# Adding a tile's weighted values over the nine taps on TensorE instead of VectorE

## The chip, the cores and the metric

The kernel runs on one core of a Trainium2 chip. The metric is the time of one execution in microseconds (us), as the device measures it; the median of three runs is given. A profile of one more execution is read beside it; its times count from the start of its span. Engine names in it: PE is TensorE's matmul, PEld its weight load, DVE is VectorE, ACT ScalarE, POOL GpSimd, SP SyncE. L358 is line 358 of the kernel before.

## The reference, cut to what matters

Four images of 32 x 32 tokens with 64 channels pass through three layers: a deformable convolution attention, a full attention over the 1024 tokens of an image, and a mixture of eight experts with the two best kept. The change is in the first layer. Its core, for each token n and each of four groups g of 16 channels:

```python
out = gather(y0, x0) * (1 - wy_) * (1 - wx_) + gather(y0, x0 + 1) * (1 - wy_) * wx_ \
    + gather(y0 + 1, x0) * wy_ * (1 - wx_) + gather(y0 + 1, x0 + 1) * wy_ * wx_
...
attn = jax.nn.softmax(jnp.einsum('bgnc,bgckn->bgnk', qf, ks_), axis=-1)
out = jnp.einsum('bgnk,bgckn->bgnc', attn, vs_)
```

Every token looks at nine taps (k), each tap is read at a position between four pixels (the corners), and the softmax runs over the nine taps. So an output channel is a sum over 9 taps x 4 corners of a gathered value times one weight.

## The kernel before, in words

**Tiles.** Each image is eight tiles of 128 tokens (T = 8), a token to a partition; the 32 tiles are numbered t = 8 b + tile. For each image a table of pixel neighbourhoods lies in HBM: one row holds the four corners' keys and values of one group at one pixel.

**Gathering.** GpSimd gathers for a tile one row per token for each of the 36 pairs of group and tap (L357 to L361): 36 indirect DMAs in image 0, 32 in the others, where the last tap of each group comes ready made from TensorE (`whole_taps`, four taps per image, one after the other; `whole` on VectorE weights its parts). The rows land in one of two halves of `nbr`, tile t in half t % 2. GpSimd starts tile t + 2 when VectorE has written that half's indices (`fill`, L1146, at the end of `attend` of tile t).

**Sampling a tile** is `attend` on VectorE (L1149 to L1196): wait for the gather, multiply keys by the query (L1166), add over channels (L1169), a few small steps to the softmax with one exponential on ScalarE (L487), weights of taps and corners (L1185), multiply the values (L1187) into `prod`, 36 x 4 x 16 values a token, and add them over taps and corners (L1189) into `otok`. After an image's eighth tile VectorE signals `stage2_done`, for which TensorE's `project` waits (L830).

**Order of the work.** All five engines run programs written out by hand and wait on semaphores; each works strictly in its written order. VectorE's order is `turn0` to `turn3` and `tail` (L1327 to L1402): in `turn0` it samples image 0 while the tables of images 1 and 2 are made (`first_stage` on TensorE; `statistics`, `split_queries`, `query_tokens`, `positions` on VectorE) and the whole taps of images 1 and 2; in `turn1` image 1, with the table of image 3 and attention and experts of image 0; in `turn2` image 2 with attention of image 1 and the whole taps of image 3; in `turn3` image 3 with attention of image 2; `tail` is attention and experts of image 3. ScalarE's order has the exponential of tile 4 and of tile 9 behind the second half of a table's copies (L590 and L591, L606 and L607). In attention, `maxima` reduces sixteen score tiles per head (L1245) from two banks that TensorE fills in turn (`scores`, L884); in head 0 TensorE builds the later heads' operands in between (`stack`, L869). `keep_awake` (L682) is matmuls whose result nobody reads.

**What the change touches.** One PSUM bank, `desk`, holds the tile's query and its weights of taps and corners; VectorE alone uses it before.

Of the kernel before, what the change touches and what calls it, by code (L numbers as in the profile page):

```python
# [101 lines left out]
def build(nc, x, consts, taps, select, out):  # L102
    ctx = ExitStack()
    with ctx:
# [137 lines left out]
        qdesk = desk[:, 0:C].rearrange("p (g c) -> p g c", g=G)  # L242
        wdesk = desk[:, C:C + 4 * GK].rearrange("p (j k) -> p j k", k=4)
# [31 lines left out]
        entry_loaded1 cleared steps3b steps3c steps3d steps3n""".split()  # L275
# [388 lines left out]
        def _(pe):  # L664
# [20 lines left out]
            def first_stage(b):  # L685
# [6 lines left out]

# [34 lines left out]
                pe.wait_ge(s["filters_ready"], 1)  # L727
                hold(pe, s["q1_kept"], b * 6 + 6, s["pe_mark"])
# [31 lines left out]
            def whole_taps(b):  # L760
# [51 lines left out]
                for n in range(first, first + NW):  # L812
# [83 lines left out]
            def attention(c, apart=True):  # L896
# [19 lines left out]

                for i in range(2 * T):
                    scores(c, 0, i)
                    if i >= 2 and i % 2 == 0 and i < 2 * STACKS - 2:
                        stack(c, i // 2 + 1)  # L920
                hold(pe, s["stack_kept"], c * (STACKS - 1) + STACKS - 1, s["pe_mark"])
                maxima_row(c, 0)
                for u in range(UNITS):
                    h, hf = u // 2, u % 2
                    if hf == 0:
                        hold(pe, s["row_kept"], c * NH + h + 2, s["pe_mark"])
                        if apart and h < NH - 1:
                            for i in range(2 * T):
                                scores(c, h + 1, i)
                    for m in range(T):  # L930
# [10 lines left out]
                        if u >= 2 and m == 2:  # L941
                            fold(u - 2)
                        if h < NH - 1 and (hf, m) == ((0, 3) if apart else (1, T - 1)):
# [7 lines left out]
            def mixture(c):  # L951
# [4 lines left out]
                keep_awake(c, 26)  # L956
                for t in range(T):
# [11 lines left out]
                for t in range(T):  # L969
                    if t >= len(expert_banks):  # L970
                        hold(pe, s["expert_used"], c * T + t - len(expert_banks) + 1, s["pe_mark"])
                    pe.matmul(expert(t), tT[:, t * P:t * P + P], cst("experts"), start=True, stop=True)\
                        .then_inc(s["expert_ready"], 1)
                hold(pe, s["expert_used"], c * T + T, s["pe_mark"])

            first_stage(0)
            for b in (1, 2):
                first_stage(b)
                whole_taps(b)
            pe.wait_ge(s["sel_ready"], 2)  # L980

            pe.sem_inc(s["row_kept"], 1)
            project(0)
            first_stage(3)
            for part in (stacks, attention, mixture):
                part(0)
            for part in (project, stacks, attention, mixture):
                part(1)
            whole_taps(3)
            for part in (project, stacks, attention, mixture):  # L990
                part(2)
# [6 lines left out]
        def _(dve):  # L998
# [149 lines left out]

            def attend(b, tile):  # L1149
# [385 lines left out]
```

## Time and profile before

| what | value |
|---|---|
| three runs | 1638.59, 1640.61, 1641.04 us; median 1640.61 us |
| profiled execution | 1635.63 us, its span 1633.8 us |
| granted TensorE clock, mean | 0.737 of full speed |
| PE busy | 1034.2 us (63%) |
| DVE busy | 1023.4 us (63%) |
| ACT busy | 430.0 us (26%) |
| POOL busy | 1038.7 us (64%) |
| gathers, L358, 1056 of them | 1008.8 us busy, 365.0 us idle before them put down to issue |
| sum over taps and corners, L1189, 32 of them | 128.3 us busy |

Busy time is time in which an engine works on an instruction; no engine is busy for much more than 64% of the span, so the table alone doesn't say what sets the end. Idle time stands beside the instruction that ended it, with what released that instruction; "issue" is time in which the engine waited for nothing that the profile shows. The profiled execution took 5 us less than the median of the three runs.

### The profile page before, as it was taken

Reading aid. Unit: us, or ns where it says so; the run is one execution under the profiler, and the core shown is the slowest. Engines: PE = TensorE matmul, PEld = TensorE weight load, DVE = VectorE, ACT = ScalarE, POOL = GpSimd, SP = SyncE. Lnnn points to the kernel's source line nnn. Section 1 sums busy time; section 2 is a strip of 40 time slices with the busy share of each in tenths; the row PEclk is TensorE's granted clock in tenths of the full one; section 3 lists DMA queues with packets and bytes.
Section 4 is the critical chain, followed back from the end, with each engine's and each line's share of the span. In section 5 each row is a group of like instructions: output and inputs, shape, how many; then the busy total and the mean of one; then the engine's idle time right before and its main releaser. Section 6 shows DMA issues by size and latency. Waiting matters only on the chain.

```text
span 1633.8 us, 13638 instructions
## 1 busy us (share of the span) xinstructions
PE 1034.2 (63%) x4636; PEld 436.4 (27%) x4636; DVE 1023.4 (63%) x1348; ACT 430.0 (26%) x699; POOL 1038.7 (64%) x1080
## 2 busy tenths in 40 slices
PE   3877885768539576753447746587547748007787
PEld 1535422543215221121211102343311103004213
DVE  5326668357754688667578736756578845834637
ACT  2333313222023233320122322131222421004551
POOL 7077777777777776777777777775676777740000
PEclk9987876878659577775675767697765767558897
DMA  3113222322222221212112221221111222210000
GB/s 142 65 49 116 58 59 56 116 54 59 58 55 84 85 52 46 56 52 62 53 52 55 55 55 52 57 60 45 47 51 49 55 55 55 60 31 1 0 1 7
DMA packets 69884, 90.55 MB, mean 55 GB/s; under 512 B 46400, under 2 KB 47424, under 8 KB 69568
## 3 DMA queue, kind: packets, MB, share of 16 engines
q0 software_dynamic: 33792, 69.27, 15.8%
q1 hardware_dynamic: 10880, 17.31, 3.1%
q10 hardware_dynamic: 25152, 3.15, 1.2%
q8 instruction: 39, 0.64, 0.2%
q14 instruction: 21, 0.17, 0.0%
HBM read 76.56 MB, written 13.11 MB: 55 GB/s over the span
## 4 chain that ended last, share of the span: by engine, by line
PE 31%; DVE 27%; POOL 21%; issue 15%; ACT 4%; DMA 1%; SPq 0%; ACTq 0%; POOLq 0%; DVEq 0%
POOL arena L358 21%; PE PA L792 4%; DVE arena L1189 4%; DVE arena L1140 3%; PE PA L884 2%; DVE pmax L1245 2%; DVE arena L1187 2%; DVE arena L1166 2%; DVE arena L1169 2%; PE PC L707 2%; PE PA L707 2%; PE PB L905 2%; PE PB L806 2%; PE PD L780 1%; PE PA L734 1%
## 5 line engine op out<-in xcount | busy, mean ns | idle before, releaser
L358 POOL DMA_INDIRECT arena<-neighbourhoods,arena x1056 | 1008.8, 955 | 406.2 <-issue 365.0
L543 ACT ACTIVATE arena<-PC 128x512 f32<-128x512 f32 x256 | 142.6, 595 | 249.8 <-PE PC L937 248.2
L1245 DVE TENSOR_REDUCE pmax<-PA 128x1 f32<-128x512 f32 x256 | 165.6, 687 | 46.8 <-PE PA L884 46.5
L884 PE MATMUL PA<-arena 96*128 96x512 bf16 x256 | 127.2, 518 | 98.5 <-DVE pmax L1245 56.1
L1166 DVE TENSOR_TENSOR arena<-arena,desk 128x2304 f32<-128x2304 f32 x32 | 81.7, 2554 | 156.6 <-issue 124.0
L937 PE MATMUL PC<-arena 99*128 99x512 bf16 x256 | 110.2, 477 | 97.4 <-ACT arena L543 83.5
L670 PE MATMUL PA<-const,arena 128*64 128x128 f32 (+1 forms) x128 | 24.4, 355 | 179.7 <-DVEq L1393 67.0
L1189 DVE TENSOR_REDUCE arena<-arena 128x64 f32<-128x2304 f32 x32 | 128.3, 4008 | 1.1
L1140 DVE TENSOR_TENSOR arena<-PA,arena 128x1024 f32<-128x1024 f32 x48 | 58.8, 1225 | 101.5 <-PE PC L792 86.7
L905 PE MATMUL PB<-arena 128*32 128x512 f32 x512 | 87.6, 770 | 6.9 <-ACT ov L538 5.7
L792 PE MATMUL PA<-arena 32*128 32x512 f32 x192 | 70.6, 819 | 29.8 <-DVE arena L1140 23.4
L487 ACT ACTIVATE arena<-arena 128x36 f32<-128x36 f32 x32 | 7.5, 233 | 287.7 <-DVE arena L1176 287.6
L1187 DVE TENSOR_TENSOR arena<-arena,desk 128x2304 f32<-128x2304 f32 x32 | 81.7, 2554 | 1.1
L1169 DVE TENSOR_REDUCE arena<-arena 128x144 f32<-128x2304 f32 x32 | 81.7, 2553 | 1.1
L937 PEld LDWEIGHTS PC<-arena 99*128 99x128 bf16 x256 | 22.9, 103 | 217.6 <-issue 214.8
L682 PE MATMUL PE<-sel,ident 128*128 128x512 bf16 x308 | 80.7, 416 | 0.0
L884 PEld LDWEIGHTS PA<-arena 96*128 96x128 bf16 x256 | 25.3, 103 | 207.0 <-issue 204.7
L707 PE MATMUL PC<-arena,wparts 128*128 128x512 bf16 x216 | 57.8, 430 | 35.1 <-DVE arena L1032 22.6
L792 PE MATMUL PC<-arena 32*128 32x512 f32 x192 | 70.6, 819 | 0.0
L670 PEld LDWEIGHTS PA<-const,arena 128*64 128x64 f32 (+1 forms) x128 | 17.8, 155 | 189.0 <-issue 187.7
L806 PE MATMUL PB<-arena 128*32 128x512 f32 x384 | 58.8, 689 | 9.9 <-DVE arena L1140 9.9
L1140 DVE TENSOR_TENSOR arena<-PC,arena 128x1024 f32<-128x1024 f32 x48 | 58.3, 1214 | 0.0
(239 smaller groups left out, 1570.1 us busy)
## 6 DMA issues: line engine op xcount, KB each, us to landing
arena<-neighbourhoods,arena POOLq DMA_INDIRECT x1056
neighbourhoods<-arena SPq DMA_DIRECT2D x8, 1280.0 KB
arena<-taps_in SPq DMA_DIRECT2D x1, 2768.0 KB, 11.8
whole_entries<-arena ACTq DMA_DIRECT2D x12, 128.0 KB, 2.3
arena<-whole_entries ACTq DMA_DIRECT2D x24, 64.0 KB, 2.4
const<-consts_in SPq DMA_DIRECT2D x1, 1084.0 KB, 9.4
y_out<-arena SPq DMA_DIRECT2D x4, 256.0 KB, 2.7
arena<-select_in SPq DMA_DIRECT2D x1, 768.0 KB, 13.1
```

What stands on the lines that cost most here:

```text
L358: pool.indirect_dma_start(out=nbr[:, h, j, :], out_offset=None, in_=tables[b], in_offset=bass.IndirectOffsetOnAxis(ap=slot[:, h, j:j + 1], ...
L543: act.activation(PT[:, (u * T + m) % RING, :], t_bank[m % 2], ACT.Exp).then_inc(s["probs_ready"], 1)
L707: pe.matmul(bank, w[:, k, m0:m0 + P], xparts[i // 2][:, 16 * hf + ky:16 * hf + ky + 16, kx:kx + W], start=(k == 0 and i == 0), stop=False)
L792: last = pe.matmul(bank[:, 512 * (r % 2):512 * (r % 2) + 512], pick[rows, P * q:P * q + P], y_hat[n % 2][rows, 512 * hf:512 * hf + 512], s ...
L884: pe.matmul(s_bank[i % 2], qs[0:KS, q:q + P], ks[0:KS, k:k + 512], start=True, stop=True)\
L905: last = pe.matmul(pv_bank[q:q + 32, :], vslot[:, m, u // 2, :], PT[:, (u * T + m) % RING, :], start=(m < 4), stop=(m >= 4))
L937: pe.matmul(t_bank[m % 2], ks[0:KS + 3, k:k + P], qs[0:KS + 3, q:q + 512], start=True, stop=True)\
L1140: V.tensor_tensor(weights[i % 2][:, 2 * pair:2 * pair + 2, :], bank[:, :].rearrange("p (c n) -> p c n", c=2), across, ALU.mult)\
L1166: ch.link(V.tensor_tensor(prod.rearrange("p (g j c) -> p g j c", g=G, c=HC), keys, qdesk.unsqueeze(2).to_broadcast([P, G, 4 * K2, HC]), AL ...
L1169: ch.link(V.tensor_reduce(kd[:, :, :].rearrange("p j k -> p (j k)"), prod.rearrange("p (j c) -> p j c", c=HC), AX.X, ALU.add))
L1189: ch.link(V.tensor_reduce(otok[:, tile, :].rearrange("p (g c) -> p g c", g=G), prod.rearrange("p (g j c) -> p g c j", g=G, c=HC), AX.X, AL ...
L1245: V.tensor_reduce(pmax[:, i:i + 1], s_bank[i % 2], AX.X, ALU.max).then_inc(s["max_ready"], 1)
```

## The change

The sum over the nine taps moves to TensorE: nine matmuls with the identity as stationary operand (128 x 128, fp32) add `prod`'s nine slices of 256 columns (4 groups, 4 corners, 16 channels) into 256 columns of the bank `desk` (`sdesk`). VectorE then adds only the four corners from there (`finish_sum`, 256 values a token instead of 2304). It does this one sampling later: at the head of the next tile's `attend`, and after an image's last tile ahead of `stage2_done`. Tile 31 is added by VectorE as before. TensorE does a tile's nine matmuls at places written into its order: within `whole_taps` (tiles 0, 1, 4, 5, 22), within `first_stage` (2, 3, 8), beside the scores (9, 16, 24 in head 0; 10, 11, 17, 18, 25, 26 in heads 2 and 3), behind the last unit but one of attention (12, 19, 27), in `mixture` behind `keep_awake` (13, 20, 28) and between the experts (14, 21, 29), and ahead of `project` (6, 7, 15, 23, 30).

```diff
+        sdesk = desk[:, 256:512].rearrange("p (g k c) -> p g k c", g=G, k=4)
...
+            def value_sum(t, k):
+                if k == 0:
+                    hold(pe, s["weighted"], t + 1, s["pe_mark"])
+                last = pe.matmul(sdesk, cst("ident"), prod.rearrange("p (g j c) -> p g j c", g=G, j=K2)[:, :, k, :],
+                                 start=(k == 0), stop=(k == K2 - 1))
+                if k == K2 - 1:
+                    last.then_inc(s["summed"], 1)
+            def value_sums(t):
+                for k in range(K2):
+                    value_sum(t, k)
...
@@ first_stage
                 pe.matmul(PB[:, 0:2], cst("pair"), small[:, 6:8], start=True, stop=True)\
                     .then_inc(s["pair_ready"], 1)
+                if early is not None:
+                    value_sums(early)
...
                 pe.wait_ge(s["filters_ready"], 1)
+                if late is not None:
+                    value_sums(late)
@@ whole_taps
                         mix(n, i - 1)
+                        if i == 2 and n % NW in sums:
+                            value_sums(sums[n % NW])
@@ attention
                     scores(c, 0, i)
+                    sum_beside(tb, i)
...
                                 scores(c, h + 1, i)
+                                if h:
+                                    sum_beside(tb + h, i)
@@ mixture
                 keep_awake(c, 26)
+                if tb is not None:
+                    value_sums(tb + 4)
@@ order of TensorE
+            first_stage(1)
+            whole_taps(1, {0: 0, 2: 1})
+            first_stage(2, 2, 3)
+            whole_taps(2, {0: 4, 2: 5})
+            value_sums(6)
             pe.wait_ge(s["sel_ready"], 2)
             pe.sem_inc(s["row_kept"], 1)
+            value_sums(7)
             project(0)
+            first_stage(3, None, 8)
...
+            whole_taps(3, {2: 22})
+            value_sums(23)
+            project(2)
...
@@ VectorE
+            def finish_sum(b, tile):
+                last = (tile - 1) % T
+                dve.wait_ge(s["summed"], b * T + tile)
+                V.tensor_reduce(otok[:, last, :].rearrange("p (g c) -> p g c", g=G),
+                                sdesk.rearrange("p g k c -> p g c k"), AX.X, ALU.add).then_inc(s["steps2"], 1)
+                dve.wait_ge(s["steps2"], (b * T + tile) * (S2 - 1))
             def attend(b, tile):
+                if tile:
+                    finish_sum(b, tile)
...
-                ch.link(V.tensor_reduce(
-                    otok[:, tile, :].rearrange("p (g c) -> p g c", g=G),
-                    prod.rearrange("p (g j c) -> p g c j", g=G, c=HC), AX.X, ALU.add))
+                if t == TILES - 1:
+                    V.tensor_reduce(
+                        otok[:, tile, :].rearrange("p (g c) -> p g c", g=G),
+                        prod.rearrange("p (g j c) -> p g c j", g=G, c=HC), AX.X, ALU.add).then_inc(s["steps2"], 1)
...
                 attend(0, 7)
+                finish_sum(0, T)
                 dve.sem_inc(s["stage2_done"], 1)
```

## Rows read from the trace of the kernel before

**Rows 1.** The view of one line, L358: durations (least, median, most), and what ended idle time.
```profile
L358 POOL DMA_INDIRECT arena<-neighbourhoods,arena x1056: 939/944/1941, 83.0 to 1450.5; - x176
  DVE arena L1146: 41.2, 10
```
**Rows 2.** Timeline of POOL: start, us, instruction, idle before it with its releaser.
```profile
447.63 0.95 POOL L358 DMA_INDIRECT arena<-neighbourhoods,arena  x1 [2.34 <-DVE arena L1146]
...
618.95 0.94 POOL L358 DMA_INDIRECT arena<-neighbourhoods,arena  x1 [9.23 <-DVE arena L1146]
...
1115.47 0.94 POOL L358 DMA_INDIRECT arena<-neighbourhoods,arena  x1 [13.10 <-DVE arena L1146]
...
1251.71 0.94 POOL L358 DMA_INDIRECT arena<-neighbourhoods,arena  x1 [5.58 <-DVE arena L1146]
```
**Rows 3.** Timeline of DVE: the start of sampling of tiles 9, 20 and 31.
```profile
529.40 2.55 DVE L1166 TENSOR_TENSOR arena<-arena,desk 128x2304 f32<-128x2304 f32 x1 [21.03 <-issue]
...
982.90 2.56 DVE L1166 TENSOR_TENSOR arena<-arena,desk 128x2304 f32<-128x2304 f32 x1 [23.49 <-issue]
...
1453.14 2.56 DVE L1166 TENSOR_TENSOR arena<-arena,desk 128x2304 f32<-128x2304 f32 x1 [24.78 <-issue]
```
**Rows 4.** Lines of DVE by form: shapes, count, busy us, mean ns, idle before.
```profile
L1189 DVE TENSOR_REDUCE arena<-arena 128x64 f32<-128x2304 f32 x32 | 128.3, 4008 | 1.1
...
L1169 DVE TENSOR_REDUCE arena<-arena 128x144 f32<-128x2304 f32 x32 | 81.7, 2553 | 1.1
```
**Rows 5.** Lines of PE by form, and timeline of PE: fp32 matmuls of 512 columns.
```profile
L954 PE MATMUL PA<-arena,const 128*128 128x512 f32 x16 | 7.8, 611 | 5.4 <-ACT arena L551 5.4
...
1006.66 1.95 PE L954 MATMUL PA<-arena,const 128*128 128x512 f32 x4 [1.36 <-ACT arena L551]
...
1049.90 1.91 PE L972 MATMUL PC<-const,tT 65*128 65x512 f32 x2
```
**Rows 6.** Stretches: us, busy us of PE, PEld, DVE, ACT, POOL, granted clock, DMA share, GB/s.
```profile
342.40:362.90 20.50, 16.11 (x114) 8.05 (x113) 9.42 (x8) 9.79 (x13) 15.60 (x17) 1.00 0.20 53
434.60:465.30 30.70, 3.58 (x15) 2.25 (x14) 26.01 (x32) 1.81 (x4) 21.66 (x24) 0.50 0.22 56
```
**Rows 7.** Timeline of a whole tap: DVE's last weighting, and what it waits for.
```profile
358.66 1.23 DVE L1140 TENSOR_TENSOR arena<-PA,arena 128x1024 f32<-128x1024 f32 x1 [0.83 <-PE PA L792]
```
**Rows 8.** Timelines and chain of waits of the third first stage, to tile 4's exponential.
```profile
269.07 8.57 PE L707 MATMUL PC<-arena,wparts 128*128 128x512 bf16 x27 [7.53 <-DVE arena L1032]
277.69 6.12 PE L707 MATMUL PC<-arena,wparts 128*128 128x512 bf16 x27
...
319.86 0.19 DVE L1179 TENSOR_REDUCE small<-arena 128x4 f32<-128x36 f32 x1 [1.75 <-ACT arena L487]
```
**Rows 9.** Timelines of DVE and PE at the end of image 0.
```profile
439.52 2.56 DVE L1187 TENSOR_TENSOR arena<-arena,desk 128x2304 f32<-128x2304 f32 x1
446.75 0.22 DVE L1160 COPY desk<-arena 128x64 f32<-128x64 f32 x1
...
462.41 1.89 PE L670 MATMUL PA<-const,arena 128*64 128x128 f32 x8 [26.98 <-DVEq L1350]
```
**Rows 10.** Timeline of ACT: tile 9's exponential behind the table's copies.
```profile
535.93 0.23 ACT L487 ACTIVATE arena<-arena 128x36 f32<-128x36 f32 x1 [2.87 <-DVE arena L1176]
```
**Rows 11.** Timeline of DVE: four maxima of head 0, image 0.
```profile
579.79 2.59 DVE L1245 TENSOR_REDUCE pmax<-PA 128x1 f32<-128x512 f32 x4 [0.34 <-PE PA L884]
```
**Rows 12.** Timeline of PE in the mixture of image 1, and behind its experts.
```profile
1008.46 5.77 PE L682 MATMUL PE<-sel,ident 128*128 128x512 bf16 x26
...
1016.02 1.08 PE L960 MATMUL PB<-const,arena 128*128 128x64 f32 x8 [0.95 <-DVE arena L1269]
...
1056.01 3.51 PE L765 MATMUL PC<-const,arena 128*32 128x128 f32 x64 [4.20 <-DVE arena L1307]
```
**Rows 13.** Timelines of DVE and PE at the end of image 2.
```profile
1154.80 2.55 DVE L1187 TENSOR_TENSOR arena<-arena,desk 128x2304 f32<-128x2304 f32 x1
...
1161.55 1.89 PE L670 MATMUL PA<-const,arena 128*64 128x128 f32 x8 [11.68 <-DVEq L1381]
```

More of the change, by code:

```diff
@@ L684, in _, with first_stage @@
             pe.wait_ge(s["loaded_c"], 16)
-            def first_stage(b):
+            def value_sum(t, k):
[8 more added lines that the diff above has]
+                    value_sum(t, k)
+            def first_stage(b, early=None, late=None):
                 hold(pe, s["xin_ready"], b * 2 + 2, s["pe_mark"])
@@ L758, in first_stage, with whole_taps @@
                 hold(pe, s["off_read"], b + 1, s["pe_mark"])
-            def whole_taps(b):
+            def whole_taps(b, sums):
                 first = (b - 1) * NW
@@ L915, in fold, with sum_beside @@
                         .then_inc(s["folded"], 1)
+                def sum_beside(t, i):
+                    if tb is not None and 4 <= i < 4 + K2:
+                        value_sum(t, i - 4)
                 for i in range(2 * T):
                     scores(c, 0, i)
+                    sum_beside(tb, i)
                     if i >= 2 and i % 2 == 0 and i < 2 * STACKS - 2:
@@ L942, in attention @@
                             fold(u - 2)
+                        if tb is not None and u == UNITS - 2 and m == T - 1:
+                            value_sums(tb + 3)
                         if h < NH - 1 and (hf, m) == ((0, 3) if apart else (1, T - 1)):
@@ L949, in attention, with mixture @@
                 hold(pe, s["osum_kept"], c * 2 + 2, s["pe_mark"])
-            def mixture(c):
+            def mixture(c, tb=None):
                 for hf in range(2):
@@ L973, in mixture @@
                         .then_inc(s["expert_ready"], 1)
+                    if t == len(expert_banks) - 1 and tb is not None:
+                        value_sums(tb + 5)
                 hold(pe, s["expert_used"], c * T + T, s["pe_mark"])
             first_stage(0)
-            for b in (1, 2):
-                first_stage(b)
-                whole_taps(b)
+            first_stage(1)
[3 more added lines that the diff above has]
+            value_sums(6)
             pe.wait_ge(s["sel_ready"], 2)
             pe.sem_inc(s["row_kept"], 1)
+            value_sums(7)
             project(0)
[L984 to L991, printed above, removed]
+            first_stage(3, None, 8)
+            stacks(0)
+            attention(0, 9)
+            mixture(0, 9)
+            value_sums(15)
+            project(1)
+            stacks(1)
+            attention(1, 16)
+            mixture(1, 16)
+            whole_taps(3, {2: 22})
+            value_sums(23)
+            project(2)
+            stacks(2)
+            attention(2, 24)
+            mixture(2, 24)
+            value_sums(30)
             project(3)
@@ L1366, in turn1 @@
                 attend(1, 7)
+                finish_sum(1, T)
                 dve.sem_inc(s["stage2_done"], 1)
```

15 lines of the change are left out of this document (9 added, 6 removed).

## The prediction

> **What bounds the kernel now.** No engine is busy for more than 64% of the span, so I looked first at what can't be moved. In the view of GpSimd's line, 1056 gathers run from 83.0 to 1450.5 us, 944 ns each plus 0.30 us of issue [rows 1]: about 45 us a tile in image 0, 40 us later. The only other idle time there is ten waits for VectorE's `fill`, 41.2 us with their issue; at most 38 us can be got back, whatever VectorE saves. GpSimd's timeline shows where: ahead of tiles 8, 12, 24 and 27, and smaller ones ahead of 25 and 26 [rows 2]. Behind the last gather come tile 31's sampling at 1453.14 [rows 3] and the tail; both stay as they are, since tile 31 keeps its reduce. So the change is worth exactly what `fill` of tiles 6, 10 and 22 to 25 (each frees the half for the tile two later) comes earlier. Every other `fill` has its 10 us or more to spare, or its tile starts when its gather lands; VectorE waits 21 to 25 us at the head of tiles 9, 20 and 31 [rows 3]. Thirty-two removals of 4 us are therefore not 128 us; six chains of VectorE decide.
>
> **What a tile costs.** Removed: one L1189, 4.01 us [rows 4] with 0.03 of issue, 4.04. Added on VectorE: a reduce of 256 values from PSUM. Its price by the two reduces in the trace, both of 2304 values: L1169 (short stride) gives 1.04 ns a value, L1189 1.67 ns [rows 4]; with some 0.15 fixed that is 0.42 or 0.58. I take 0.58, as the new one is strided too. A tile on a chain is so 3.46 us shorter, and 4.04 where its finish falls in time in which VectorE waits.
> The Trainium skill (VectorE: DVE Perf Modes, The TRN2 errata) gives a PSUM-to-SBUF operation 120 cycles and one per element at 0.96 GHz; that would be an estimate of 0.39 for the new reduce, 1.3 us over the seven finishes on the path. [...]
> Added on TensorE: nine fp32 matmuls of 256 columns. In the trace each fp32 matmul is two records; four of 512 columns take 1.95 us [rows 5], against 0.222 us for a bf16 record of that width (26 in 5.77) [rows 12], so fp32 costs 0.44 a record, 0.22 at 256 columns, 18 records 3.9 us. That is at the full clock (2.4 GHz), which the stretch within the whole taps has: granted 1.00. At the end of image 0, TensorE idles and 0.50 (1.2 GHz) is granted [rows 6]; one 512-column matmul at such a clock takes 1.91 [rows 5], so nine small ones 7.7. I take 5.8 there, the middle, plus 0.1 until VectorE sees it. Far bounds for nine at the full clock: 2.4, if each costs what one of 64 columns does (L960, eight records in 1.08 [rows 12]), and 8.0, if each costs what one of 512 does.
>
> **First chain, tile 0 to `fill`(8).** Minus is earlier. Tile 0: −4.04. Whole tap 0 with sums(0): VectorE's last weighting there waits for TensorE (0.83 at the one shown) [rows 7], so 3.9 of matmuls delay it by some 3.8. Tile 1: −3.46. Whole tap 2 with sums(1): +3.5. Tile 2: −3.46, in all −3.7. Sums(2) lie in TensorE's 7.53 us of idle before the third first stage's convolution: nothing, and they may lift the clock, since the first half of that convolution takes 8.57 and the second 6.12 [rows 8]; I credit half, −1.3. Sums(3), in the same stage ahead of the table's second half: +3.9, in all −1.1. This reaches ScalarE's copies, behind which tile 4's exponential stands; VectorE waits 1.75 for it already [rows 8]. Tile 4: −4.04, its finish lies in that slack. Whole tap with sums(4): +3.5; tile 5: −3.46; whole tap with sums(5): +3.9; tile 6: −3.46. Sum: −4.7 at the half that tile 8 needs; its wait holds only 2.0 (2.34 less issue) [rows 2].
>
> **Second chain, end of image 0 to `fill`(12).** Tile 6's weighting comes 4.7 − 4.04 = 0.6 earlier. Before, tile 7 started at 446.75, 4.7 after tile 6's weighting ended (439.52 + 2.56) [rows 9]; now it waits for sums(6) of a TensorE with nothing else to do: 5.8 + 0.1 + 0.58 = 6.5, so +1.2. The same after tile 7: before, `project` followed the weighting by some 4.8; now 6.5, so +2.9. Against it, the slow L670 behind (1.89 [rows 9]) may run at a better clock: −0.4, +2.5. Sums(8) in `first_stage(3)`: +3.9, +6.4. Tile 9's exponential stands behind that stage's copies on ScalarE, which was ready 2.87 before VectorE asked [rows 10]: +3.6. Tile 9: −4.04, −0.5 in all. Sums(9) beside head 0: VectorE's maxima, 2.59 for four, wait 0.34 for scores [rows 11]; a pair of score tiles with two more matmuls is 6 × 0.22 + 4 × 0.22 = 2.2 against a period of 1.5, over 4.5 pairs +3.1. Tile 10: −3.46. Sum −0.9, in a wait of 9.23 [rows 2]: tile 12's gathers, and all behind, start 0.9 earlier.
>
> **Third chain, tile 20's landing to `fill`(25).** It starts anew at 982.90 [rows 3]. In the mixture, sums(20) stand behind `keep_awake`, which ends at 1014.23; the second half of L960 ran at 1016.02 to 1017.10 after waiting 0.95 [rows 12], now it and the half before end at 1014.23 + 3.9 + 2.1 = 1020.2: +3.1. Tile 21: −3.46. Sums(21) between the experts: beside ScalarE's copies, nothing. L765 behind, 3.51 after 4.20 of idle [rows 12], may gain 0.8. Tile 22: −3.46; −4.7 at tile 24, whose wait of 13.10 takes it. Whole tap with sums(22): +3.5; tile 23: −3.46; −4.7 at tile 25. End of image 2: from the weighting (1154.80 + 2.55) to `project` 4.2 before [rows 13], now 6.5; the weighting comes 0.6 earlier (4.7 − 4.04), so `project` +1.7, with a credit of 0.4 for L670 +1.3. Tile 24: −4.04, its finish in a wait: −2.7 at tile 26. Sums(24) beside head 0: +3.1; tile 25: −3.46: −3.1 at tile 27, whose wait is 5.58 [rows 2].
> Sum: −0.9 − 3.1 = −4.0. The profiled execution took 1635.6 and becomes 1631.6; it lies 5.0 under the median, so on the median's level 1636.6. Sums of other tiles lie beside waiting gathers. Cover that would cost if gone: tiles 12, 19 and 27 are finished 9 to 14 us after their sums.
>
> **Ends.** With all after-idle sums at the low clock (7.7: +1.9 each for tiles 6, 7 and 23) and without the 1.6 of credits in chains two and three, the sum is −4.0 + 5.7 + 1.6 = +3.3: 1643.9. With 3.9 there instead of 5.8, credits twice as large and 0.42 for seven finishes it is −4.0 − 5.7 − 1.6 − 1.1 = −12.4: 1628.2. The far price of nine enters at five places more (tiles 8, 9, 20, 22, 24): 2.4 gives −7.5 beyond the low end, 8.0 gives +20 beyond the high one; both stay outside my range, as 256 columns stand between 64 and 512 and the rows go with the columns.
>
> **Rivals.**
> *Better: the added work keeps TensorE's clock up.* At the end of image 0 the granted clock is 0.50 [rows 6], and what follows idle time is slow, as the convolution's first half [rows 8]. If nine fp32 matmuls ahead lift it, this is the low end above: −12.4, about 1628. Against it: sums of 4 to 8 us are short beside idle stretches of 27 us [rows 9].
> The Trainium skill (TensorE: Matmul & The Clock Gate, The HAM clock gate) says throttled is the default state and that activity releases it, idle time brings it back. By that rule the time would be this rival's, 1628; the rows agree so far that the low clock follows idle time.
> *Slower: TensorE's order makes sums block the next thing.* Sums wait at the head of TensorE's queue for VectorE's weighting; at the end of image 0 sums(6) and (7) stand between VectorE and its own next step, and sums(8) ahead of the table behind which ScalarE holds tile 9's exponential. Each place gives VectorE a wait as long as the matmuls instead of its own reduce of 4.04. With x us above 3.9 at the five places of tiles 8, 9, 20, 22 and 24 the sum is −4.0 + 5x: it decides from nine matmuls at 4.7 us; at 6 it is +6.5, 1647, as tile 12 and everything behind start later. For it: the 0.50 rows; against it: 1.00 within the whole taps [rows 6].
> *No change:* the places of sums eat each saving, 1640.6 within 1 us.
>
> **How the numbers follow.** Forecast 0.45 (1632 to 1641), better 0.22, slower 0.28, no change 0.05. A measurement of this kernel can tell 0.2%, 3.3 us, from no change. Of the forecast's share some 0.25 is faster than 1637.3 and 0.2 the same; all of the better rival faster; of the slower one 0.24 slower and 0.04 the same; no change the same. That is 0.47 faster, 0.29 the same, 0.24 slower. Range 1626 to 1648, which leaves out 0.07 on either side.
>
> **What would show it.** Right: waits ahead of tiles 8, 12, 24 and 27 shorter by 2.0, some 1, 4.7 and little; a finish of 0.58; sums of 3.9 within the whole taps and near 5.8 at image ends; tile 9's exponential some 3.6 later. Wrong: sums of over 5 us in running stretches, tile 12 starting later than before, a wait ahead of a gather that had none, or the clock near 1.00 at the ends of images.

## The result, and the profile after

The changed kernel took 1630.16 us (median of four runs, 1629.78 to 1630.87) against 1640.82 us for the kernel before in the same series: a ratio of 0.9927, interval 0.9908 to 0.9947. In a later series the same kernel took 1631.68 us against 1638.33, ratio 0.9955 (0.9935 to 0.9975). So it is faster by 7 to 11 us. The forecast was 4.0 and the rival that was called better had 12.4: the gain lies between them, and the range holds the time because it reaches down to that rival. The profiled execution took 1629.78 us, its span 1628.0. The kernel before spreads more widely from run to run (1634.7 to 1646.0 in one series of 25) than the 3.3 us on which the chances were built, so steps are read below from several profiles of each kernel.

The parts "busy time of each engine" and "granted clock in 40 slices" of the page of the kernel after, and the second part for the kernel before:

```profile
PE 1118.3 (69%) x5194; PEld 545.6 (34%) x5194; DVE 915.5 (56%) x1348; ACT 429.3 (26%) x699; POOL 1036.5 (64%) x1080
...
PEclk9987977988769778887776867787876878658797
```

```profile
PEclk9987876878659577775675767697765767558897
```

VectorE lost 108 us of work, TensorE took on 84, and the span fell by 6: nearly all of the saving lay beside waits, as the chains of the prediction had it. The lines by form show the two new groups:

```profile
L690 PE MATMUL desk<-arena,const 128*128 128x256 f32 x558 | 166.4, 439 | 98.6 <-DVE arena L1242 98.6
...
L1198 DVE TENSOR_REDUCE arena<-desk 128x64 f32<-128x256 f32 x31 | 13.1, 422 | 102.0 <-PE desk L690 100.5
```

L690 are the nine matmuls (558 records, 18 a tile), L1198 is the finish: 0.42 us, the lower of the two prices that the prediction had. Of its 100.5 us of idle about half stand in place of waiting for the gather: the idle time ahead of the sampling's first multiplication fell from 156.6 to 108.8 us. The sums alone are 166.4 us, while TensorE's busy time rose by 84. The lines of all its other matmuls add up to 55 us less than before (1108.8 for 1163.7; overlapping records make such sums larger than the busy time), at a mean granted clock of 0.794 for 0.737.

What GpSimd's gathers waited for is L359 now; the views of that line in the kernel after and, in the next fences, in second profiles of both kernels (before, then after) answer to [rows 1]:

```profile
L359 POOL DMA_INDIRECT arena<-neighbourhoods,arena x1056: 940/944/1812, 83.2 to 1442.8; - x176
...
  DVE arena L1191: 34.5, 7
```

```profile
L358 POOL DMA_INDIRECT arena<-neighbourhoods,arena x1056: 938/944/1947, 82.9 to 1456.5; - x176
...
  DVE arena L1146: 44.8, 10
```

```profile
L359 POOL DMA_INDIRECT arena<-neighbourhoods,arena x1056: 938/944/1942, 84.9 to 1441.4; - x176
...
  DVE arena L1191: 29.6, 7
```

The waits for `fill` fell from 41.2 and 44.8 us to 34.5 and 29.6, by 11 on the mean of each pair. The median gather is 944 ns in all of them, and all gathers together took 2.5 us less. Against that, GpSimd's issue took 1.9 us more, and the tail behind the last gather took 184.3 us in both profiles after and 182.4 and 178.5 before; so the spans fell by 5.8 and 9.3. Where the waits for `fill` shrank GpSimd's timeline says, beside [rows 2]:

```profile
615.75 0.95 POOL L359 DMA_INDIRECT arena<-neighbourhoods,arena  x1 [7.73 <-DVE arena L1191]
...
1107.60 0.95 POOL L359 DMA_INDIRECT arena<-neighbourhoods,arena  x1 [10.55 <-DVE arena L1191]
1155.58 0.94 POOL L359 DMA_INDIRECT arena<-neighbourhoods,arena  x1 [8.35 <-DVE arena L1191]
1198.91 0.94 POOL L359 DMA_INDIRECT arena<-neighbourhoods,arena  x1 [1.98 <-DVE arena L1191]
1243.87 0.94 POOL L359 DMA_INDIRECT arena<-neighbourhoods,arena  x1 [5.30 <-DVE arena L1191]
```

Tile 8 no longer waits (in the second profile of before it does not wait either), and tile 12 starts 3.2 us earlier than in [rows 2], tile 24 7.9, tile 27 7.8.

### The profile page after: what moved, and what is told of

Its sections match the earlier page's. It is cut to its first block, busy times and chain, and to the rows that moved or that the text cites. A ratio compares the mean times of both kernels' runs of the same rounds, so it can differ in the third digit from the quotient of the medians.

```text
span 1628.0 us, 14788 instructions
## 1 busy us (share of the span) xinstructions
PE 1118.3 (69%) x5194; PEld 545.6 (34%) x5194; DVE 915.5 (56%) x1348; ACT 429.3 (26%) x699; POOL 1036.5 (64%) x1080
## 4 chain that ended last, share of the span: by engine, by line
PE 36%; POOL 26%; DVE 21%; issue 11%; ACT 4%; DMA 1%; POOLq 0%; SPq 0%; DVEq 0%; ACTq 0%
POOL arena L359 26%; PE PA L810 4%; PE desk L690 4%; PE PC L723 3%; PE PA L723 3%; DVE arena L1185 3%; DVE arena L1242 2%; PE PA L904 2%; DVE arena L1221 2%; DVE arena L1224 2%; PE PA L752 2%; PE PB L824 2%; DVE pmax L1303 2%; PE PD L798 2%; PE PB L925 1%
## 5 line engine op out<-in xcount | busy, mean ns | idle before, releaser
L359 POOL DMA_INDIRECT arena<-neighbourhoods,arena x1056 | 1006.6, 953 | 400.6 <-issue 366.0
L690 PE MATMUL desk<-arena,const 128*128 128x256 f32 x558 | 166.4, 439 | 98.6 <-DVE arena L1242 98.6
L1303 DVE TENSOR_REDUCE pmax<-PA 128x1 f32<-128x512 f32 x256 | 167.0, 688 | 56.8 <-PE PA L904 56.8
L690 PEld LDWEIGHTS desk<-arena,const 128*128 128x128 f32 x558 | 123.9, 226 | 136.4 <-issue 113.6
L904 PE MATMUL PA<-arena 96*128 96x512 bf16 x256 | 113.9, 463 | 61.7 <-DVE pmax L1303 43.7
L1221 DVE TENSOR_TENSOR arena<-arena,desk 128x2304 f32<-128x2304 f32 x32 | 81.7, 2554 | 108.8 <-DMA arena<-neighbourhoods,arena 107.0
L925 PE MATMUL PB<-arena 128*32 128x512 f32 x512 | 82.0, 724 | 6.8 <-ACT ov L539 6.0
L810 PE MATMUL PA<-arena 32*128 32x512 f32 x192 | 66.7, 776 | 20.7 <-DVE arena L1185 14.7
L671 PE MATMUL PA<-const,arena 128*64 128x128 f32 (+1 forms) x128 | 21.0, 319 | 74.9 <-DVEq L1454 37.3
L1198 DVE TENSOR_REDUCE arena<-desk 128x64 f32<-128x256 f32 x31 | 13.1, 422 | 102.0 <-PE desk L690 100.5
L810 PE MATMUL PC<-arena 32*128 32x512 f32 x192 | 66.8, 778 | 0.0
L824 PE MATMUL PB<-arena 128*32 128x512 f32 x384 | 56.9, 667 | 13.0 <-DVE arena L1185 13.0
```

The lines of the kernel that those rows point to most:

```text
L359: pool.indirect_dma_start(out=nbr[:, h, j, :], out_offset=None, in_=tables[b], in_offset=bass.IndirectOffsetOnAxis(ap=slot[:, h, j:j + 1], ...
L690: last = pe.matmul(sdesk, cst("ident"), prod.rearrange("p (g j c) -> p g j c", g=G, j=K2)[:, :, k, :], start=(k == 0), stop=(k == K2 - 1))
L810: last = pe.matmul(bank[:, 512 * (r % 2):512 * (r % 2) + 512], pick[rows, P * q:P * q + P], y_hat[n % 2][rows, 512 * hf:512 * hf + 512], s ...
L904: pe.matmul(s_bank[i % 2], qs[0:KS, q:q + P], ks[0:KS, k:k + 512], start=True, stop=True)\
L1221: ch.link(V.tensor_tensor(prod.rearrange("p (g j c) -> p g j c", g=G, c=HC), keys, qdesk.unsqueeze(2).to_broadcast([P, G, 4 * K2, HC]), AL ...
L1303: V.tensor_reduce(pmax[:, i:i + 1], s_bank[i % 2], AX.X, ALU.max).then_inc(s["max_ready"], 1)
```

## Experiments

Most of them let VectorE add some tiles itself again. The edit, called "own" with a list of tiles, is one and the same:

```diff
+OWN = {8, 31}                       # here: tile 8
             def value_sum(t, k):
+                if t in OWN:
+                    return
...
             def finish_sum(b, tile):
+                if b * T + tile - 1 in OWN:
+                    return
...
-                if t == TILES - 1:
+                if t in OWN:
                     V.tensor_reduce(otok[:, tile, :] ...
```

**The kernel before, unchanged.**

> The kernel before, unchanged, profiled once more. The profiled execution of before took 1635.6 us, its other runs 1638.6 to 1641.8; the changed kernel was 5.8 us faster by profile against profile and 10.7 by the medians. Theory A (the clock): at image ends TensorE of the kernel before falls to half clock in a varying part of the executions, so that times between 1635 and 1642 come with different granted clocks and longer waits ahead of tiles 12 and 24 to 27; a second profile then shows these waits some 3 to 5 us longer in sum, where the time is near 1640. Theory B (the gathers): the difference is in the gathers' own durations (sum of L358 1008.8 us in the first profile), the waits ahead of the six tiles stay within 1 us. Theory C: the tail behind the last gather (182.4 us in the first profile) is longer by some 5.

Measured: 1637.75 us for the profiled execution, 1635.1 to 1643.3 for ten. The waits for `fill` were 3.6 us longer than in the first profile (44.8 against 41.2; tile 24 alone 15.62 against 13.10), the gathers 2.4 longer (1011.2 against 1008.8), the tail 3.9 shorter. A's longer waits came, but not its lower clock (0.743 against 0.737); B's longer gathers came, but the waits did not stay within 1 us; C's tail went the other way. So none of the three holds as it was written. What this gives for reading is a scale: two profiles of the same program differ by 2 to 4 us at each of these three places.

**Tiles 0, 1, 4, 5 and 22 added by VectorE** (own {0, 1, 4, 5, 22}).

> The changed kernel, but VectorE adds tiles 0, 1, 4, 5 and 22 itself as before, right after weighting; no sums stand within the whole taps. Theory A: the whole taps are bound by TensorE, VectorE waits there anyway, so its 4.04 us reduce ahead of them is hidden and nine matmuls inside them cost 4.15 us at full price. Undoing tile 22 brings tile 23, the end of image 2 and fill of tiles 25 to 27 about 4 us earlier: 1630.2 - 4 = 1626; tiles 0 to 5 give nothing, as no wait is left ahead of tile 8. Tile 24's gathers start 4 us later, which their following wait takes. Rival: the reduce is on the path there as everywhere, so the two cancel: 1630 within 1 us.

Measured: 1629.92 us, ratio 0.9952 (0.9932 to 0.9972): the rival. From the end of tile 22's weighting to tile 23's sampling it took 35.7 us; with the sums, 37.3 and 35.3 in the two profiles of the changed kernel; before, 35.8 and 36.0. (The 37.3 has a fall of TensorE's clock in it: its L844 takes 3.62 us, and the same matmuls 1.97 in the 35.7 and the 35.3.) Within this pair of whole taps nine matmuls cost what the reduce had cost, as the prediction's +3.5 and −3.46 had it. Not so at tile 0: from its sampling to tile 1's it took 51.0 us here and 54.2 and 54.3 in the kernel after, so there the sums cost 3.2 more than the reduce.

**Tile 8 added by VectorE** (own {8}).

> The changed kernel, but VectorE adds tile 8 itself, so that first_stage(3) holds no sums. Theory A: sums(8), 4.05 us ahead of the table's second half, are what makes tile 9's exponential late behind the copies on ScalarE (VectorE waits 3.38 us for it in the changed kernel, 0.30 before); without them fill(12) is 3.1 us earlier and so is everything behind: 1627. Rival: VectorE's reduce of tile 8 comes back on the path to the queries' split, 4.05 us, and delays the same copies as much: 1630 to 1631.

Measured: 1627.66 us, ratio 0.9925 (0.9902 to 0.9948). Tile 9's exponential, on ScalarE's and VectorE's timelines, first in the kernel after (VectorE's wait), then here (ScalarE):

```profile
537.55 0.19 DVE L1234 TENSOR_REDUCE small<-arena 128x4 f32<-128x36 f32 x1 [3.38 <-ACT arena L488]
```

```profile
538.84 0.23 ACT L489 ACTIVATE arena<-arena 128x36 f32<-128x36 f32 x1 [0.75 <-DVE arena L1235]
...
617.32 0.95 POOL L360 DMA_INDIRECT arena<-neighbourhoods,arena  x1 [5.24 <-DVE arena L1193]
```

In the kernel after VectorE waits 3.38 for ScalarE; here ScalarE waits 0.75 for VectorE, and tile 12's wait falls from 7.73 to 5.24. From `project`'s first matmul to the step behind that exponential it takes 70.3 us here, 72.8 and 72.7 in the two profiles of the kernel after. So theory A holds for its place, with 2.5 for 3.1. Tile 12's gathers themselves start no earlier in this profile (617.32; after: 615.75 and 617.88), as it was already later at `project`, and a later run shows what else can move this place. In the time of the whole kernel a gain over the kernel after can't be told (0.9902 to 0.9948 against 0.9908 to 0.9947).

**Tiles 6, 7 and 23 added by VectorE** (own {6, 7, 23}).

> The changed kernel, but VectorE adds tiles 6, 7 and 23 itself, so that no sums stand at the ends of images 0 and 2. Theory A (waits): project(0) starts 2.3 us earlier and with it tile 9's exponential, project(2) some 2.3 us earlier and with it tiles 24 and 25: -4 to -5, 1625 to 1626. Theory B (clock): the sums also bring TensorE to 2.4 GHz ahead of project (L671 1.03 us against 1.89 before, granted 0.50 there before); without them project and what follows run at 1.2 GHz again and the 2.3 us are given back: 1630 within 1.5 us, or slower.

Measured: 1627.18 us, ratio 0.9940 (0.9918 to 0.9961). TensorE's timeline at the end of image 2 here:

```profile
1156.58 1.89 PE L672 MATMUL PA<-const,arena 128*64 128x128 f32 x8 [11.69 <-DVEq L1446]
...
1159.66 3.65 PE L678 MATMUL PB<-const,tT 65*128 65x64 f32 x16 [0.34 <-ACT tT L501]
```

and at the ends of images 0 and 2 in the kernel after:

```profile
438.72 5.58 PE L690 MATMUL desk<-arena,const 128*128 128x256 f32 x18 [7.53 <-DVE arena L1242]
457.84 6.25 PE L690 MATMUL desk<-arena,const 128*128 128x256 f32 x18 [13.54 <-DVE arena L1242]
464.76 1.03 PE L671 MATMUL PA<-const,arena 128*64 128x128 f32 x8 [0.67 <-DVEq L1409]
...
474.73 1.06 PE L671 MATMUL PA<-const,arena 128*128 128x128 f32 x8 [1.71 <-ACT arena L371]
...
1161.34 1.03 PE L671 MATMUL PA<-const,arena 128*64 128x128 f32 x8 [0.67 <-DVEq L1442]
...
1163.57 2.08 PE L677 MATMUL PB<-const,tT 65*128 65x64 f32 x16 [0.77 <-ACT tT L500]
```

The time lies between the two theories and doesn't decide; the rows speak for B. Without the sums `project` starts with its transposes at the lower of the clock's two levels (1.89, 1.2 GHz), and the line behind takes 3.65; behind the sums they take 1.03 (2.4 GHz) and 2.08. Tile 12's wait is 7.72 here as there. At the end of image 2 the time from tile 23's weighting to tile 24's sampling is 34.1 here against 32.7 and 33.1 in the kernel after, though `project` begins 2.6 to 3.1 us sooner after the weighting: the sums pay for their own wait there.

**The changed kernel again.**

> The changed kernel once more, for its spread on the chip of the next three: about 1627 to 1631. From the start of tile 20's sampling to the first gather of tile 27 its first profile took 265.3 us, three kernels with the same code in that stretch but for one or three tiles 261.6 to 262.1; I expect 262 to 265 again, and 1.0 to 2.0 us for L785 (the weights of image 3's whole taps), which took 3.51 and 3.64 in the two profiles of before.

Measured: 1631.68 us, ratio 0.9955 (0.9935 to 0.9975); 261.4 us for the stretch, just under the expected 262 to 265, and L783, the line called L785 in that text, 1.96 us, as expected.

**Tile 21 added by VectorE** (own {21}), **and tile 21 added by both.** The second edit:

```diff
+                if t in TWICE:              # (21,)
+                    V.tensor_reduce(otok[:, tile, :] ...).then_inc(s["reduced"], 1)
+                    dve.wait_ge(s["reduced"], 1 + sum(u < t for u in TWICE))
                 if t == TILES - 1:
```

> The changed kernel, but VectorE adds tile 21 itself; no sums stand between the experts of image 1, so that TensorE idles there as before. Looked at: the time from the end of tile 21's weighting to the start of tile 22's sampling (56.8 and 60.6 us in the two profiles of before; 51.8 to 55.0 in four of the changed kernel and its variants). Theory A (the sums themselves raise the clock for what follows): it goes back to 56 or more, and L785 takes 3.5 us again instead of 2. Rival (only VectorE's reduce counts): 51.8 + 4.0 = 55.8 less its finish 0.45 = 55.4, with L785 at 2. The whole kernel: A 1630 + 4 to 5, rival 1630 + 3.6.

> The changed kernel, but VectorE adds tile 21 as before too (its result is then written over by the sum from TensorE). Against own_21 it has the same work on VectorE and 0.45 us more, and nine matmuls more on TensorE. Theory A (the sums raise the clock): the time from the end of tile 21's weighting to the start of tile 22's sampling is about 55.8 and so 1 to 3 us shorter than in own_21, with L785 at 2 us. Rival (no gain from matmuls as such): it is 0.45 us longer than in own_21, with L785 as there.

Measured: own_21 1633.97 us, ratio 0.9971 (0.9957 to 0.9985); both_21 1642.47, ratio 1.0023 (1.0001 to 1.0046), some of it in a place that its edit doesn't touch: tile 12 waits 10.65 in its profile for 7.72. There, within `first_stage(3)`, TensorE's granted clock falls in the midst of matmuls of unchanged code, without any idle time, as two stretches of both_21 show (the columns are us; busy us of PE, PEld, DVE, ACT, POOL; granted clock; DMA share; GB/s):

```profile
524.30:535.30 11.00, 11.00 (x71) 7.50 (x71) 5.78 (x5) 1.19 (x2) 8.26 (x10) 1.00 0.37 102
535.40:542.00 6.60, 6.60 (x31) 5.92 (x30) 1.07 (x5) 1.79 (x3) 5.08 (x6) 0.50 0.21 57
```

The matmuls ahead of the table's last copies take 1.06 us there and 0.60 in every other profile but one, and VectorE waits 6.98 us for tile 9's exponential instead of some 3.3. Why the clock falls there is open.

From the end of tile 21's weighting to tile 22's sampling: 60.8 and 61.1 us, against 51.8 in the changed kernel's second profile. The matmuls for the weights of image 3's whole taps, with the idle time ahead of them, in five kernels: the second profile of before, the second of after, own_21, both_21, and one that follows (own_21_awake):

```profile
1055.10 3.64 PE L765 MATMUL PC<-const,arena 128*32 128x128 f32 x64 [4.21 <-DVE arena L1307]
```

```profile
1052.40 1.96 PE L783 MATMUL PC<-const,arena 128*32 128x128 f32 x64 [0.87 <-DVE arena L1365]
```

```profile
1056.32 3.64 PE L785 MATMUL PC<-const,arena 128*32 128x128 f32 x64 [4.21 <-DVE arena L1369]
```

```profile
1059.24 3.64 PE L784 MATMUL PC<-const,arena 128*32 128x128 f32 x64 [4.86 <-DVE arena L1371]
```

```profile
1055.36 1.95 PE L785 MATMUL PC<-const,arena 128*32 128x128 f32 x64 [0.19 <-DVE arena L1372]
```

My theory A for both_21 fell: with the sums in place and VectorE's reduce back, L784 is as slow as without the sums. In these five the level goes with the idle time ahead: 0.19 and 0.87 us with 1.95, 4.21 and more with 3.64; own_21 and before stand on the same side. The sums end late enough and VectorE comes early enough only together: the saving on VectorE shortens TensorE's idle time.

That 60.8 and 51.8 are 9 us apart is not all due to the reduce. The first profile of the changed kernel has the same 1.95 us in L783, and the stretch took 55.0, because the clock falls further on, within the whole taps; L844 in its first profile and in its second:

```profile
1075.97 3.12 PE L844 MATMUL PB<-const,ov 128*128 128x32 f32 x16 [0.72 <-ACT ov L468]
```

```profile
1078.25 1.97 PE L844 MATMUL PB<-const,ov 128*128 128x32 f32 x16 [0.71 <-ACT ov L468]
```

The same fall is in own_21 (2.67), both_21 (2.84) and the second profile of before (2.92), and not in the first of before (1.97). Like with like, the stretch is 5 to 6 us shorter in the changed kernel (55.0 against 60.6 to 61.1 with that fall, 51.8 against 56.8 without); the other 3 to 4 come and go in the kernel before as in the changed one. The view by stretches, with columns as above, of the second profile of before, the second of after and own_21:

```profile
1042.20:1102.70 60.50, 45.59 (x304) 26.93 (x308) 36.07 (x30) 17.12 (x23) 45.87 (x49) 0.77 0.22 59
```

```profile
1043.40:1095.10 51.70, 45.35 (x326) 26.93 (x326) 32.65 (x30) 17.12 (x23) 39.15 (x42) 0.92 0.24 61
```

```profile
1043.40:1104.20 60.80, 45.87 (x304) 27.22 (x308) 36.13 (x31) 17.12 (x23) 43.09 (x46) 0.76 0.22 57
```

TensorE's busy time is the same 45 to 46 us in all three, though the second has 22 records more on the page: at 0.92 of the full clock it does more work in as much time. Both falls, at the weights and within the whole taps, are in the first and the third of these views.

**All 31 tiles added by both** (TWICE = 0 to 30).

> The changed kernel, but VectorE adds tiles 0 to 30 as before too (its result is then written over by the sum from TensorE). So TensorE works as in the changed kernel, with every wait of it, and VectorE saves nothing: what the change costs and gives by TensorE alone. If VectorE's saving on the chains is what matters: reduces of tiles 9 and 10 put tile 12 some 8 us later than in the changed kernel, those of 20, 21, 24 and 25 put tile 27 another 12 to 16 later: 1650 to 1654. If the gain were the clock alone: 1630 to 1635. Tiles 0, 1, 4, 5 and 22 stand ahead of whole taps, 2, 3 and 8 ahead of waits: nothing.

Measured: 1674.28 us, ratio 1.0223 (1.0184 to 1.0261), slower than expected by 20 us and far from what the clock alone would give. GpSimd's waits:

```profile
269.49 0.94 POOL L360 DMA_INDIRECT arena<-neighbourhoods,arena  x1 [4.58 <-DVE arena L1192]
410.65 0.94 POOL L360 DMA_INDIRECT arena<-neighbourhoods,arena  x1 [4.79 <-DVE arena L1192]
465.18 0.94 POOL L360 DMA_INDIRECT arena<-neighbourhoods,arena  x1 [9.86 <-DVE arena L1192]
...
642.92 0.94 POOL L360 DMA_INDIRECT arena<-neighbourhoods,arena  x1 [16.23 <-DVE arena L1192]
```

The first three are not in the changed kernel; they are in image 0, where I had written "nothing" for tiles 0 to 5. From tile 5's sampling to tile 6's it took 54.1 us (after: 45.6; before: 49.0 and 45.2). Neither the reduce nor the matmuls hide beside the other there; the change exchanges one for the other, and with both the stretch grows by 8.5, more than the reduce's 4.0. The clock has a part in it: the same 218 records of TensorE took 44.2 us at a granted clock of 0.72 in this stretch, and 36.7 at 0.85 in the kernel after.

**Matmuls that nobody reads in place of the sums.** Three kernels fill TensorE's idle time. Ahead of L785 in own_21:

```diff
+                if c == 1:
+                    for _ in range(12):
+                        pe.matmul(PD[:, :], ident16[:, :], sel[:, 0:512], start=True, stop=True)
                 hold(pe, s["expert_used"], c * T + T, s["pe_mark"])
```

> own_21 (VectorE adds tile 21 itself, no sums between the experts of image 1) with twelve bf16 matmuls of 512 columns behind the last expert of image 1, written to bank PD and read by nobody; VectorE's work is that of own_21. They fill the 4.2 us in which TensorE idles ahead of L785. Theory A (what counts is how long TensorE has idled): L785 takes 2 us instead of 3.6 and the whole taps behind run at the full clock, so that the time from the end of tile 21's weighting to the start of tile 22's sampling falls from 60.8 to 55 to 57, and tile 24 starts 4 to 5 us earlier. Rival (the clock is set elsewhere, the difference between 51.8 and 60.8 came from VectorE): 60 to 62, as the matmuls only add work.

Measured: 1633.88 us, ratio 0.9979 (0.9962 to 0.9996), as own_21. L785 takes 1.95 us, as theory A has it (its row stands above), but the stretch takes 58.4, in between: within the whole taps behind, L846 (L844 of the changed kernel) takes 3.60 us here. The clock falls again within the whole taps, and whether it does so differs from profile to profile of one kernel. What decides that is not settled.

Ahead of the last `project`, in own {8} (own_8_awake):

```diff
             value_sums(30)
+            keep_awake(3, 130)
+            pe.wait_ge(s["weighted"], 32)
+            keep_awake(3, 14)
             project(3)
```

> own_8 (VectorE adds tile 8 itself) with 130 matmuls that nobody reads behind sums(30) and 14 more behind tile 31's weighting, so that TensorE doesn't idle for 37 us ahead of project(3). The tail behind the last gather is the same code in all kernels so far and took 178.5 to 184.5 us; project, the stacks and the first scores in it ran at half clock. If idle time sets the clock: L673 (the transposes of project) takes 1.0 instead of 1.9 us, the tail is 5 to 8 us shorter, about 176, and the kernel 1621 to 1623. If the clock falls again at the first wait of 2 us behind it: 1 to 3 us, 1625 to 1627. If the clock doesn't follow the matmuls: nothing.

Measured: 1626.36 us, ratio 0.9915 (0.9896 to 0.9935). TensorE's timeline:

```profile
1465.51 1.04 PE L672 MATMUL PA<-const,arena 128*64 128x128 f32 x8
...
1475.39 1.89 PE L672 MATMUL PA<-const,arena 128*64 128x128 f32 x8 [3.30 <-DVE arena L1278]
...
1478.47 3.75 PE L868 MATMUL PA<-tT,const 65*128 65x512 f32 x4
```

The first transposes run at 1.04; after 3.30 us of idle the next take 1.89, and the products behind them 3.75: the clock falls again, as in the second of the three expectations. Its gain can't be told from none: the tail took 183.2 us, in own_8 184.3, and without any edit to it 178.5 to 184.5. This profile also shows how far own_8's 5.24 holds: tile 12 waits 9.76 here, though no sums(8) stand there either, as the clock falls within `first_stage(3)` in the same place as in both_21, again without idle time.

Ahead of `project(0)` and `project(2)`, in own {6, 7, 23} (own_ends_awake), and the same with tile 8 too:

```diff
-            value_sums(6)
...
+            hold(pe, s["weighted"], 7, s["pe_mark"])
+            keep_awake(0, 76)
-            value_sums(7)
+            hold(pe, s["weighted"], 8, s["pe_mark"])
+            keep_awake(0, 16)
...
-            value_sums(23)
+            keep_awake(2, 28)
+            hold(pe, s["weighted"], 24, s["pe_mark"])
+            keep_awake(2, 16)
```

> own_ends (VectorE adds tiles 6, 7 and 23 itself) with matmuls that nobody reads in TensorE's idle time ahead of project: 76 behind tile 6's weighting and 16 behind tile 7's, 28 behind image 3's whole taps and 16 behind tile 23's weighting. In own_ends project's first transposes took 1.89 us at both places and the next line 3.65; in the changed kernel, behind the sums, 1.03 at image 0. Theory A (idle time sets the clock, and the sums at image ends paid for their wait by ending it): the transposes take 1.0, project and what follows run at the full clock without the 2.3 us of wait; the wait ahead of tile 12 falls from 7.7 to 5.5, tile 27 comes some 2 us earlier: own_ends' 1627 becomes 1623. Rival (the clock falls again within project, or the copies on ScalarE are bound by something else): 1626 to 1628.

> own_ends_awake, and VectorE adds tile 8 itself as in own_8: the version that I expect to be the fastest. Tile 9's exponential then waits for no sums at all; the wait ahead of tile 12 was 5.24 in own_8. If the two gains add: 3 to 4, and the kernel 1620 to 1622; if the exponential is by then bound by its own tile: as own_ends_awake, 1623 to 1627.

Measured: 1628.71 us, ratio 0.9933 (0.9916 to 0.9950), and 1629.45, ratio 0.9933 (0.9911 to 0.9954). In the first, TensorE at the end of image 2:

```profile
1154.15 1.03 PE L672 MATMUL PA<-const,arena 128*64 128x128 f32 x8
...
1156.38 1.97 PE L678 MATMUL PB<-const,tT 65*128 65x64 f32 x16 [0.77 <-ACT tT L501]
```

So 1.89 and 3.65 become 1.03 and 1.97 with nothing changed but the matmuls in the idle time ahead, which shows that the idle time had set them. From tile 20's sampling to tile 27's first gather this profile took 258.5 us, the shortest of all (own_ends: 262.1), and the profiled execution 1624.75; but the times of the two kernels can't be told from that of own_ends (ratios 0.9933, 0.9933 and 0.9940). The expected 1623 and 1620 to 1622 were missed. No version tried is faster than the changed kernel by more than the measurements can tell.

## Why the prediction was right, and where it was off

The direction, the range and the structure (a few waits of GpSimd set the end; most of the saving is hidden) held. The size, 4.0, was too small by a factor of about two, and what was missing is what the better rival had named. Two slips of the working are small: 31 reduces were removed and not 32, and the sum at tile 24 is −4.6 and not −4.7. Step by step, each kernel in two profiles, before | after:

| step of the prediction | predicted | measured |
|---|---|---|
| finish of 256 values | 0.58 us | 0.42 |
| nine matmuls in running stretches | 3.9 | 4.05 to 4.15 |
| nine matmuls after idle time | 5.8 | 5.6 to 7.1 |
| tile 0's sampling to tile 1's, with the finish | +0.3 | 49.5, 51.1 \| 54.2, 54.3: +3.9 |
| tile 22's weighting to tile 23's sampling | 0 | 35.8, 36.0 \| 37.3, 35.3: +0.4 |
| tile 20's weighting to tile 21's sampling: sums(20) and the finish | +3.7 | 38.9, 37.5 \| 41.1, 41.2: +3.0 |
| tile 24's weighting to tile 25's sampling: sums(24) | −0.4 | 34.6, 35.4 \| 34.4, 34.7: −0.5 |
| end of tile 25's weighting to tile 27's gathers | −4.0 | 5.0, 5.0 \| 1.0, 1.0: −4.0 |
| tile 9's exponential late | +3.6 | VectorE waits 3.38 and 3.30, 0.30 before |
| tile 23's weighting to tile 24's sampling | +1.9 | 33.4, 33.9 \| 32.7, 33.1: −0.8 |
| tile 21's weighting to tile 22's sampling | −4.3 | 56.8, 60.6 \| 55.0, 51.8: −5.3 |
| all from tile 20's sampling to tile 27's gathers | −3.1 | 268.8, 273.4 \| 265.2, 261.4: −7.8 |

**The term that was mis-sized is the clock's credit.** The prediction gave 0.4 at the end of image 0, 0.8 at L765 and 0.4 at the end of image 2. Measured: at image 0 `project` starts 2.35 us later (464.76 against 462.41 in [rows 9]), but its transposes take 1.03 for 1.89 and those of the next stage 1.06 for 1.94, with the shorter matmuls between them, and ScalarE's table copies behind the second half of the convolution in `first_stage(3)` start only 0.34 late (500.17 for 499.83): 2.0 given back. The second profiles give the same 2.0 (`project` 3.54 later, the copies 1.54). At L765 it is 1.6 in the one line. At image 2 the step came out 2.7 below its +1.9, so with the 0.4 already in it the credit is 3.1. Together 6.7 for 1.6, which takes −4.0 to −9, and the finishes at 0.42 take it to −10. That is to be held against the start of tile 27's gathers, which came 11.2 earlier on the mean of each pair (1251.71 and 1256.90 before, 1243.87 and 1242.33 after); about 1 us stays open. own_ends and own_ends_awake show the cause for the image ends, both_21 and own_21_awake for L765, there with the amendment that it is the idle time and not the matmuls as such.

The better rival named this mechanism, and as to the cause it was right: rows that the prediction itself quoted ([rows 6], 0.50; [rows 9], 1.89) showed that TensorE was slow exactly where the sums were to stand. Against it I had held that sums of 4 to 8 us are short beside 27 us of idle. The runs say that this is the wrong comparison: the next matmul came 0.67 us behind the sums, and it ran at the full clock. So one of the prediction's own signs of being wrong, the clock near 1.00 at the ends of images, came for `project` there. The other signs: tile 12's wait fell by 1.5 and 1.6 (some 1 said), tile 24's by 2.6 and 8.9 (4.7), tile 27's by 0.3 and 0.8 (little). The Trainium skill (TensorE: Matmul & The Clock Gate, The HAM clock gate) says that activity releases the throttle and idle time brings it back; the rows agree: 1.03 us after 0.67 of idle, 1.89 after 3.30 or 11.69. But idle time is not all that brings it back: in both_21 and own_8_awake the clock fell in `first_stage(3)` while TensorE was busy without a gap, and in L844 it fell or did not behind the same 0.7 us of idle. In these places the measurement decides, and no run here shows the cause.

**Tile 0 was wrong.** The removed reduce was counted as 4.04 on the path. VectorE then simply waits longer for the whole tap's first product on TensorE, on VectorE's timeline of the kernel after:

```profile
164.19 1.22 DVE L1185 TENSOR_TENSOR arena<-PA,arena 128x1024 f32<-128x1024 f32 x1 [5.41 <-PE PC L810]
...
179.45 1.22 DVE L1185 TENSOR_TENSOR arena<-PA,arena 128x1024 f32<-128x1024 f32 x1 [4.91 <-PE PC L810]
```

5.41 where it was 1.36 before, and the 4.91, where it was 0.83, are the sums. It cost little in the end: tile 3's sampling starts 0.5 us later than before (269.75 against 269.22; 1.2 in the second profiles), as the waits of `statistics(2)` ahead of it take up the rest, and tile 8 does not wait all the same.

**Tile 2's sums** were hidden as said, and the whole credit came, not half: the convolution's first half took 6.11 for 8.57 [rows 8]. But the sums took 7.14, most of it at the low clock, and the convolution started no earlier:

```profile
261.48 7.14 PE L690 MATMUL desk<-arena,const 128*128 128x256 f32 x18
269.15 6.11 PE L723 MATMUL PC<-arena,wparts 128*128 128x512 bf16 x27 [0.52 <-DVE arena L1077]
```

**The slower rival** had its place right (tile 9's exponential behind sums(8), own_8) and its price wrong: its point of decision was 4.7 us for nine matmuls in running stretches, which cost 4.05 to 4.15.

The Trainium skill's estimate for the finish (VectorE: DVE Perf Modes, The TRN2 errata), 0.39, is near the 0.42 measured; a cost of the stride, for which I had taken 0.58, doesn't show in it.

## What to carry to other kernels

Work moved onto an idle engine is not priced only by its own duration: where that engine's clock follows its use, look in the profile at the first instructions behind each long wait of it, and at how long it will idle between the new work and them. Even so part of such a clock can come and go by itself: compare two profiles of each kernel that have the same falls in them. In a kernel whose end is set by a few waits, a removal is worth what those waits shrink by, and one that stands ahead of a wait for another engine is worth nothing until that engine is faster. Before one argues over 4 us, one should know how much two profiles of the same program differ.

## What was not expected of the hardware

The level at which TensorE runs L765 goes with the idle time ahead of it in every profile: 1.95 to 1.96 us behind 0.19 to 0.88 us, 3.49 to 3.64 behind 4.1 to 4.9. At other places it falls without idle time, or does not fall, in the same code, as in `first_stage(3)` and the whole taps above. The tail behind the last gather, some 529 matmul records of the same code in every kernel, took 178.5 to 184.5 us in the profiles, the shortest at a granted clock of 0.83 and the others at 0.79 to 0.82; no edit but own_8_awake's touches it, and what decides it there is open. The weight load of the fp32 identity stands on the page with 226 ns each, as long as a record of 256 columns, and still the eighteen records took 4.05 us.
